# Routed results scattered to token order per tile, then summed from plain loads

## The diff under test

SyncE no longer stores a routed tile. GpSimd scatters it by two indirect transfers into `yt_d`, where the two choices of a token lie side by side; unused pairs go to spare rows behind. The scatter of a tile is issued after the gather of the tile four later. The router computes its list of destinations with some more small operations on VectorE. In the stage of the last eight units the gathers are gone: SyncE loads the sums and both choices of a whole tile of 256 tokens by plain transfers, two units ahead, and every tile has a buffer of its own. VectorE adds the sums of two stored tiles in each of the units 2 to 7, and those of a final tile after it.

```diff
+SUM_UNITS = range(2, N_SH * FINAL + 1)
+PER_SUM = G_ROUTED // (len(SUM_UNITS) - 1)
+assert PER_SUM * (len(SUM_UNITS) - 1) == G_ROUTED
+def sums_at(u):
+    own = [("final", u // N_SH - 1)] if u % N_SH == 0 else []
+    kept = range(PER_SUM * (u - 2), min(PER_SUM * (u - 1), G_ROUTED))
+    return own + [("acc", q) for q in kept]
+SUMS = [s for u in SUM_UNITS for s in sums_at(u)]
...
+SCATTER_LAG = 4
...
-        ys_d = nc.dram_tensor("ys_d", (R_TILES * XT, D), F32).ap()
+        yt_d = nc.dram_tensor("yt_d", (TOK * TOPK + IDX_COLS * P, D), F32).ap()
...
-            def store_routed(t):
-                sp.wait_ge(y_out, t.unit() + 1)
-                dst = ys_d[bass.ds(t.i * XT, XT), :].rearrange("(k p) d -> p k d", p=P)
-                sp.dma_start(dst, yo[t.par]).then_inc(y_stored[t.par], 16)
-            for i in range(PEELED):
-                store_routed(routed_tile(i))
-            pairs = (R_TILES - 2 - PEELED) // 2
-            with sp.Fori(PEELED // 2, PEELED // 2 + pairs) as k:
-                for j in range(2):
-                    store_routed(looped_tile(k, j))
-            for i in range(PEELED + 2 * pairs, R_TILES):
-                left = R_TILES - 1 - i
-                if left < 2:
-                    load_base(final_tile(1 - left))
-                store_routed(routed_tile(i))
-            def load_acc(a):
-                if a >= ACCS:
-                    sp.wait_ge(acc_out[a % ACCS], 16 * (a // ACCS))
-                sp.dma_start(acc[a % ACCS], acc_d[ACC_TILES[a] * P:(ACC_TILES[a] + 1) * P, :]).then_inc(acc_in[a % ACCS], 16)
+            for v in range(2):
...
+                load_base(final_tile(v))
+            def load_sums(u):
+                for s in sums_at(u):
+                    kind, v = s
+                    rows, at = sum_rows(s), SUMS.index(s)
+                    if kind == "acc":
+                        sp.dma_start(acc[v], rows_of(acc_d, rows)).then_inc(acc_in[v], 16)
+                    src = yt_d[TOPK * XT * rows:TOPK * XT * (rows + 1), :].rearrange("(k p c) d -> p k c d", p=P, c=TOPK)
+                    sp.dma_start(yt[at], src).then_inc(y_in[at], 16)
+            def store_sums(s):
+                kind, v = s
+                sums, done = (acc[v], acc_out) if kind == "acc" else (yo[final_tile(v).par], y_stored[final_tile(v).par])
+                sp.wait_ge(combined, XB * TOPK * (SUMS.index(s) + 1))
+                sp.dma_start(rows_of(out, sum_rows(s)), sums).then_inc(done, 16)
...
-            for a in range(ACCS):
-                load_acc(a)
-            for v in range(FINAL):
-                for q in range(PER_FINAL):
-                    a = PER_FINAL * v + q
-                    sp.wait_ge(combined, TOPK * (COMBOS.index(("acc", a)) + 1))
-                    sp.dma_start(out[ACC_TILES[a] * P:(ACC_TILES[a] + 1) * P, :], acc[a % ACCS]).then_inc(acc_out[a % ACCS], 16)
-                    if q and a - 1 + ACCS < len(ACC_TILES):
-                        load_acc(a - 1 + ACCS)
-                if PER_FINAL * v + PER_FINAL - 1 + ACCS < len(ACC_TILES):
-                    load_acc(PER_FINAL * v + PER_FINAL - 1 + ACCS)
-                if v + 2 < FINAL:
-                    load_base(final_tile(v + 2))
-                t = final_tile(v)
-                sp.wait_ge(combined, TOPK * (COMBOS.index(("own", v, XB - 1)) + 1))
-                sp.dma_start(rows_of(out, t.rows), yo[t.par]).then_inc(y_stored[t.par], 16)
-            for a in range(ACCS):
-                sp.wait_ge(acc_out[a], 16 * len(range(a, len(ACC_TILES), ACCS)))
+                sp.wait_ge(y_stored[b], 16 * (G_ROUTED // 2))
+                sp.wait_ge(y_scattered[b], 16 * XB * (R_TILES // 2))
+            for u in SUM_UNITS[:2]:
+                load_sums(u)
+            for u in SUM_UNITS:
+                for s in sums_at(u):
+                    store_sums(s)
+                if u + 2 in SUM_UNITS:
+                    load_sums(u + 2)
+                if u % N_SH == 0 and u // N_SH + 1 < FINAL:
+                    load_base(final_tile(u // N_SH + 1))
...
+            def scatter(t, c, rows):
+                pool.indirect_dma_start(
+                    out=yt_d, out_offset=bass.IndirectOffsetOnAxis(ap=rows, axis=0), in_=yo[t.par][:, c],
+                    in_offset=None).then_inc(y_scattered[t.par], 16)
+            def scatter_static(i):
+                t = routed_tile(i)
+                pool.wait_ge(y_out, t.unit() + 1)
+                for c in range(XB):
+                    scatter(t, c, dst[:, XB * i + c:XB * i + c + 1])
+            def tile_looped(k, j):
+                t, done = looped_tile(k, j), looped_tile(k, j - SCATTER_LAG)
                 pool.wait_ge(x_turned, t.turn - 1)
                 pool.tensor_copy(gath[:, j, :], idx[:, bass.ds(t.i * XB, XB)]).then_inc(gath_copied, 1)
-                settled(pool, gath_copied, t.i - (PEELED - 1))
+                settled(pool, gath_copied, t.i * 2 - 2 * PEELED + 1)
                 for c in range(XB):
                     gather(t, c, gath[:, j, c:c + 1])
+                pool.wait_ge(y_out, done.unit() + 1)
+                pool.tensor_copy(scat[:, j, :], dst[:, bass.ds(done.i * XB, XB)]).then_inc(gath_copied, 1)
+                settled(pool, gath_copied, t.i * 2 - 2 * PEELED + 2)
+                for c in range(XB):
+                    scatter(done, c, scat[:, j, c:c + 1])
...
-            for k, combo in enumerate(COMBOS):
-                if k >= YROWS:
-                    pool.wait_ge(combined, TOPK * (k - YROWS + 1))
-                t = token_tile(combo)
-                for c in range(TOPK):
-                    pool.indirect_dma_start(
-                        out=yrow[k % YROWS][:, c], out_offset=None, in_=ys_d,
-                        in_offset=bass.IndirectOffsetOnAxis(ap=pos_i[:, c, t:t + 1], axis=0)).then_inc(y_in[k % YROWS], 16)
-                if k in FINAL_LOADS:
-                    load_final(FINAL_LOADS[k])
+                if q < SCATTER_LAG:
+                    scatter_static(R_TILES - SCATTER_LAG + q)
...
+                    then(dve.tensor_scalar(r["second"], r["partrow"], P + 0.5, None, ALU.is_gt))
+                    then(dve.tensor_tensor(r["token"], rank_bank[:, 0:IDX_COLS], r["partrow"], ALU.add))
+                    then(dve.scalar_tensor_tensor(r["token"], r["second"], -float(P), r["token"], ALU.mult, ALU.add))
+                    dve.tensor_scalar(idx[:], r["token"], -1.0, 0.0, ALU.add, ALU.max).then_inc(idx_ready, 1)
+                    then(dve.tensor_scalar(r["empty"], r["partrow"], 0.5, None, ALU.is_lt))
+                    then(dve.tensor_scalar(r["dump"], r["colc"], float(P), r["partc"][:, TOPK:TOPK + 1], ALU.mult, ALU.add))
+                    then(dve.tensor_tensor(r["dump"], r["dump"], r["empty"], ALU.mult))
+                    then(dve.scalar_tensor_tensor(r["token"], r["token"], float(TOPK), r["second"], ALU.mult, ALU.add))
+                    dve.scalar_tensor_tensor(dst[:], r["token"], -float(TOPK), r["dump"], ALU.add, ALU.add).then_inc(dst_ready, 1)
...
+            def combine(s):
+                kind, v = s
+                at = SUMS.index(s)
+                if kind == "acc":
+                    dve.wait_ge(acc_in[v], 16)
+                    sums = acc[v]
                 else:
-                    sums = yo[final_tile(combo[1]).par][:, combo[2]]
-                t = token_tile(combo)
+                    dve.wait_ge(y_out, final_tile(v).unit(N_SH - 1) + 1)
+                    sums = yo[final_tile(v).par]
+                dve.wait_ge(y_in[at], 16)
                 for c in range(TOPK):
-                    if c:
-                        dve.wait_ge(combined, TOPK * k + c)
-                    dve.scalar_tensor_tensor(sums, yrow[slot][:, c], wtop[:, c, t:t + 1], sums,
-                                             ALU.mult, ALU.add).then_inc(combined, 1)
...
+                    if u == SUM_UNITS[0]:
+                        dve.wait_ge(tops_ready, TOPK)
+                    for s in sums_at(u) if u in SUM_UNITS else ():
+                        combine(s)
+                    if u == N_SH * FINAL - 1:
+                        for s in sums_at(u + 1):
+                            combine(s)
...
-                dve.wait_ge(y_stored[t.par], 16 * t.stores)
+                if isinstance(t.g, int) and t.i < 2:
+                    dve.wait_ge(y_stored[t.par], 16 * (G_ROUTED // 2))
+                else:
+                    dve.wait_ge(y_scattered[t.par], 16 * XB * t.scatters)
```

More of the change, by code:

```diff
@@ L183, in stores, with scatters @@
     def stores(self):
-        return self.half if self.half is not None else self.g // 2
+        return self.g // 2 if self.g < G_ROUTED else (G_ROUTED + self.g - G_FINAL) // 2
+    @property
+    def scatters(self):
+        return self.half - G_ROUTED // 2 if self.half is not None else self.i // 2
     def unit(self, e=0):
@@ L263, in late_units, with sum_rows @@
         step(k)
[L266 to L278, removed]
+ACC_ROWS = FED_ROWS + REST_ROWS[:EARLY]
```

(149 more changed lines are left out.)

## The program it belongs to

```python
balanced = sigmoid(raw + routing_bias)
_, top_idx = top_k(balanced, 2)
top_w = softmax(take_along_axis(sigmoid(raw), top_idx))
combine = sum(one_hot(top_idx, 8) * top_w[..., None], axis=-2)
h_sh = gelu(einsum('bsd,nfd->bsnf', x, Wfc_sh));  shared_out = einsum('bsnf,ndf->bsd', h_sh, Wproj_sh)
h_r = gelu(einsum('bsd,efd->bsef', x, Wfc_r));    expert_out = einsum('bsef,edf->bsed', h_r, Wproj_r)
routed_out = einsum('bsed,bse->bsd', expert_out, combine)
return x + shared_out + routed_out
```

## Baseline

| | before |
|---|---|
| time, median of 3 runs | 1305.85 us (1302.28 to 1309.93) |
| profiled execution, its own time | 1308.97 us |
| its span in the profile | 1307.2 us |
| TensorE (PE) busy | 1155.9 us (88%) |
| VectorE (DVE) busy | 698.1 us (53%) |
| ScalarE (ACT) busy | 622.1 us (48%) |
| GpSimd (POOL) busy | 364.5 us (28%) |
| mean granted TensorE clock | 0.926 |

### One profiled run, no edit

The page is one execution under the profiler, slowest core; times in us unless marked ns, Lnnn a source line. Parts: engine busy times, 40 slices in busy tenths (PEclk is TensorE's granted clock), DMA queues, the critical chain, the costliest instruction groups (busy, mean ns, idle before and its releaser), DMA issues.

```text
span 1307.2 us, 25625 instructions
## 1 busy us (share of the span) xinstructions
PE 1155.9 (88%) x9320; PEld 979.8 (75%) x9321; DVE 698.1 (53%) x1195; ACT 622.1 (48%) x1117; POOL 364.5 (28%) x294
## 2 busy tenths in 40 slices
PE   2696889999989899878899899999999999995886
PEld 1465668778777778767788788999999999993665
DVE  2668766765666666666788523333333333333444
ACT  2665546656465646456444634444444444441221
POOL 0315333334252425222012111111111112116542
PEclk9787878999899989989999999999999999997888
DMA  3112020102020102254222411111111111134443
GB/s 123 49 33 65 7 67 17 58 9 73 9 73 10 57 3 95 73 177 141 64 73 84 135 34 34 50 50 49 48 48 48 48 48 48 48 93 134 138 129 102
DMA packets 59529, 86.37 MB, mean 66 GB/s; under 512 B 7233, under 2 KB 49089, under 8 KB 59329
## 3 DMA queue, kind: packets, MB, share of 16 engines
q1 hardware_dynamic: 52160, 65.42, 15.7%
q0 software_dynamic: 7296, 19.93, 5.6%
HBM read 60.16 MB, written 25.17 MB: 65 GB/s over the span
## 4 chain that ended last, share of the span: by engine, by line
PE 68%; DVE 17%; ACT 6%; issue 5%; POOL 2%; DMA 0%; SPq 0%; DVEq 0%; ACTq 0%; POOLq 0%
PE ps L1365 25%; PE ps L1345 23%; DVE W L1523 4%; PE ps L1202 4%; PE ps L1192 3%; PE ps L1356 3%; PE ps L1264 2%; PE ps L1271 2%; PE ps L1423 2%; DVE late_room L1705 1%; DVE W L1615 1%; PE ps L1325 1%; POOL W L804 1%; PE ps L1176 1%; PE ps L1307 1%
## 5 line engine op out<-in xcount | busy, mean ns | idle before, releaser
L1365 PE MATMUL ps<-W,late_room 128*128 (+1 forms) x3264 | 388.5, 278 | 19.6 <-issue 19.0
L1345 PE MATMUL ps<-late_room,W 128*128 128x256 f16 x3072 | 369.6, 280 | 36.2 <-DVE late_room L1705 20.9
L1365 PEld LDWEIGHTS ps<-W,late_room 128*128 128x128 f16 x3264 | 324.9, 100 | 71.3 <-issue 28.3
L1345 PEld LDWEIGHTS ps<-late_room,W 128*128 (+1 forms) x3072 | 305.9, 100 | 87.3 <-DVE late_room L1705 26.0
L1068 ACT ACTIVATE ps<-ps 128x512 f32<-128x512 f32 x272 | 158.7, 583 | 407.4 <-PE ps L1345 358.5
L1705 DVE SCALAR_TENSOR_TENSOR late_room<-ps,late_room 128x512 f16<-128x512 f32 x272 | 181.5, 688 | 249.2 <-ACT late_room L1073 230.7
L1073 ACT ACTIVATE late_room<-ps 128x512 f16<-128x512 f32 x272 | 155.8, 596 | 2.5
L1523 DVE SCALAR_TENSOR_TENSOR W<-W 128x512 f32<-128x512 f32 x144 | 122.1, 849 | 8.7 <-ACT W L941 5.3
L1202 PE MATMUL ps<-W 128*128 128x512 f16 x384 | 101.5, 409 | 1.5 <-DVE W L1699 1.5
L922 ACT COPY W<-ps 128x512 f32<-128x512 f32 x112 | 61.0, 589 | 46.8 <-PE ps L1264 34.6
L904 POOL DMA_INDIRECT W<-ys_d,pos_i x64 | 62.1, 970 | 56.4 <-DVE W L1902 18.3
(11 more groups left out here) (178 smaller groups left out, 1375.4 us busy)
## 6 DMA issues: line engine op xcount, KB each, us to landing
wstage<-in_w_ffn SPq DMA_DIRECT2D x40, 512.0 KB, 3.7
ys_d<-late_room SPq DMA_DIRECT2D x36, 256.0 KB
late_room<-in_x SPq DMA_DIRECT2D x8, 512.0 KB, 4.8
W<-in_x SPq DMA_DIRECT2D x8, 512.0 KB, 4.2
x2n_d<-W SPq DMA_DIRECT2D x8, 512.0 KB, 3.2
base_d<-W SPq DMA_DIRECT2D x8, 512.0 KB, 4.1
late_room<-base_d SPq DMA_DIRECT2D x16, 256.0 KB
acc_d<-late_room SPq DMA_DIRECT2D x12, 256.0 KB
```

The lines of the kernel that those rows point to most:

```text
L1345: last = pe.matmul(up_bank(n, c)[:, f * XT:(f + 1) * XT], weight(slot, d, hw, cols), x_halves[:, hx, d], start=(q == 0), stop=(q == len(pa ...
L1365: last = pe.matmul(down_bank(b)[:, c * D:(c + 1) * D], hs[b][:, hh, f, c * P:(c + 1) * P], weight(slot, DB + f // 4, hw, cols), start=(q = ...
```

## Measured

The kernel now needs 3.7% less time.

The kernel takes 1257.37 us after the change (median of 4 runs, 1255.51 to 1262.49), and 1307.84 us before it (4 runs): a ratio of 0.9629, 95% interval 0.9602 to 0.9656. The profiled execution took 1258.96 us, with a span of 1257.2 us and a mean granted clock of 0.948.

The account below looks back on a forecast made before the run. TensorE was taken to bound the routed stage until 1180 us, then lose 44 us to holes and lower clock. Getting 30 us back there and about 2 at the end gave 1306 - 32 = 1274 us, range 1257 to 1302.

Parts of the forecast that it names:

- the sum: Whole kernel: 30 us back in the last stage and about 2 us at the end, 1306 - 32 = 1274 us.
- belong to the gathers: Last stage, after 1180 us: TensorE's holes stand where GpSimd issues 61 combine gathers, 59.2 us busy.
- the gathers' traffic delays TensorE: Last stage: traffic of the combine gathers delays TensorE's instructions; inferred from coincidence, no separate size given.
- The rival: Dense traffic keeps last-stage holes; added indirect transfers cost about 0.5 us in each of 36 routed tiles: about 1320 us; slower 0.11.
- only two thirds of the loss would come back: Last stage: denser mean traffic leaves some holes, so 30 us of the 44 us lost return.
- The loss itself: Last 671 matmuls: 73 us needed, about 117.5 taken, so 44 us lost to holes and the lower clock.
- the end: After TensorE's end, 11.7 us: shorter by about 2 us, as fewer sums queue up behind late ones.
- the scatters would cost nothing: Routed stage: two scatters per tile, about 1 us each, on GpSimd busy 12.63 of 60 us; no cost.

## Review

### Why the prediction was right in direction and fell short in size

The forecast was 1274 us, with a range of 1257 to 1302; measured were 1257.37 us. Faster was right; the gain was 50 us where 32 were forecast. The measured time lies at the very edge of the range: the width of the range held it, not the sum.

**The main cause.** TensorE stood still because GpSimd issued indirect gathers in unbroken runs of 12 and 16. The change has no such runs, and the last 671 matmuls went from 122.7 to 73.2 us: 30.2 us of standing still are gone, and 19.3 us by which the matmuls themselves ran longer at the lower clock. With the gathers of the kernel before merely replaced by plain transfers from the same engine, behind the same waits (which leaves out the choice of rows), they took 73.3 us and the kernel 1255.85 us, as fast as after the whole change. With 24 gathers added back to the new kernel in two runs of 12, it took 1284.79 us; with the same 24 in runs of 4, 1263.22 us.

**That the holes** (stretches in which TensorE stands still between single matmuls) **belong to the gathers** was inferred from their standing at the same time, and was right: take the gathers away and all holes go, put long runs of them back and holes return.

**That the gathers' traffic delays TensorE** was wrong. The last stage now moves 206 GB/s without a hole, where it moved 127 with holes, and the plain transfers in place of the gathers ran at 268 GB/s without one. In the first hole, 1180 to 1197 us, the transfers moved only 109 GB/s, in packets of the same mean size as the plain ones (2.7 KB). The rival, that dense traffic of any kind would keep the holes, falls by the same numbers. This mistaken step led to the next.

**That only two thirds of the loss would come back,** because denser traffic would leave holes, was the step that mis-sized the gain. All of it came back.

**The loss itself was put at 44 us and was 49.5.** The 671 matmuls were counted rightly and would need 73 us, but TensorE's end was read as 1295.5 us. The stretch from there to the end still showed 48 matmuls and 5.18 us of busy time: TensorE worked until 1300.7 us.

**That the end,** the part after TensorE's last matmul, **would lose about 2 us** was wrong in sign. As TensorE worked longer than was read, the part after it was not 11.7 us long, but 6.5; it is 9.4 now. After the result of the last block VectorE has twelve sums to make where it had four: those of two stored tiles stand ahead of the final tile's. SyncE also issues the load of that tile's choices only at 1248.87 us, behind the stores of the unit before. With plain transfers in the old order the end took 6.4 us.

**That the scatters would cost nothing** in the routed stage was right: between the same two instructions of it lie 365.92 us before and after, though GpSimd's busy time there nearly doubled. Four indirect transfers per tile of 10.9 us, in pairs with 2.6 to 3.8 us from one pair to the next, leave TensorE at a clock of 1.00 without idle time.

**The sum of the profiled executions:** 49.5 from the last stage, less 2.9 at the end, plus 3.4 from ahead of the routed stage, makes 50.0 us. The 3.4 are no effect of the change that these runs can show: in the kernel before and in the one with plain transfers in place of its gathers, which are alike up to there, the last stage began at 1178.0 and 1171.4 us, 6.6 apart.

The Trainium skill, on the page "DMA: Bandwidth & Descriptors", section "Issuing engines are not separate DMA queues", says that transfers run on the same DMA engines whichever engine starts them, and that starting them on several engines at once saves only time of issue. For plain transfers the runs agree: plain transfers from GpSimd gave 1255.85 us, plain ones from SyncE, with the scatters, 1257.37.

What inside a gather stops TensorE stays open. It does not act on TensorE alone: beside a run of 4 gathers, ScalarE began an operation 2.8 us after its input was there (an estimate from TensorE's undisturbed block), and TensorE lost 0.3 us by it. The Trainium skill, on the page "Runtime: NRT & Kernel Launch", section "Instruction fetch mechanics", says that engines fetch instructions in blocks of 16 KiB by a DMA queue of their own, so a late block was a candidate. The trace does not bear it out: the 683 packets between 1180 and 1197 us all belonged to GpSimd's queue, and TensorE went on afterwards without one on an instruction queue having come. Nor did one come in the other three holes of that kernel.

### What to carry to other kernels

Where TensorE shows short "issue" waits between single matmuls and its clock falls, look for a run of indirect gathers on GpSimd that began 6 to 8 us earlier. Two cures are worth trying: turn the gathers into plain transfers, for which the data must already lie in order (here scatters in pairs, which cost nothing, put it there), or break their run into short ones with pauses. The second was shown here for 24 gathers added to the new kernel, not for the 64 of the kernel before. When TensorE's end is read from a table of stretches, check that the stretch behind it holds no matmuls.

### What the runs showed of the hardware

- A run of back-to-back gathers of 128 rows, 1.25 us apart, let TensorE go on for 6.1 to 7.8 us, then slowed it to one or a few matmuls at a time with waits of up to 1.8 us, until 1.9 to 3.6 us after the run. This was so for 16 and 12 gathers from one array before the change and for 12 from another in the added runs. In five of these six runs the first wait came as the fifth gather left GpSimd, in the other as the sixth did.
- Added to the new kernel, a run of 12 gathers cost 12 us of TensorE's time, and six runs of 4 cost 1.5 us together.
- ScalarE is held up too: beside a run of 4 gathers it began an operation 2.8 us late (estimated from the block of matmuls that it waits for).
- The granted clock fell with the holes: it was 0.79 in the mean over the last 671 matmuls before the change and 1.00 after it. Inside the first hole, from 1185 to 1190 us, it was 0.50, the lower level of 1.2 GHz; TensorE had been busy for only 2.05 of the 5 us before.
- A run of 32 plain transfers issued by GpSimd in 17.2 us, at a DMA share of 0.86, left TensorE without idle time and at a clock of 1.00.
